# The low half of h of eight steps made by POOL, ahead of POOL's attention work of the next step

## The edit

POOL makes `hl` of the steps 14 to 21 with the same instruction, on 128 x 256 numbers, at the start of its list for the next step: behind its ticks of the step itself and ahead of those of the next. DVE leaves these eight out. Waits on the shared count `h_split` keep the order where the two engines hand over, and in `multiply`, before DVE writes `h_t` again.

```diff
+SPLIT_POOL = range(14, 22)
...
# POOL
+            def split_h(s):
+                k, w = s % 2, width(s)
+                pool.wait_ge(F.hh_ready, s + 1)
+                pool.wait_ge(F.h_split, s)
+                ops.tensor_tensor(hl[:, k, 0:w], h_t[:, k, 0:w], hh[:, k, 0:w].bitcast(F32), ALU.subtract
+                                  ).then_inc(F.h_split, 1)
...
             for s in range(STEPS):
+                if s - 1 in SPLIT_POOL:
+                    split_h(s - 1)
                 if s in START:
                     tick1(START[s], 0)
                 for k, n in beside(s, 0):
...
# DVE
             def multiply(s):
                 k, w = s % 2, width(s)
                 dve.wait_ge(F.u_done, ups(s))
+                if s - 2 in SPLIT_POOL:
+                    dve.wait_ge(F.h_split, s - 1)
...
             def split_h(s):
                 k, w = s % 2, width(s)
                 dve.wait_ge(F.hh_ready, s + 1)
+                if s - 1 in SPLIT_POOL:
+                    dve.wait_ge(F.h_split, s)
...
             for s in range(STEPS):
...
-                if s:
+                if s and s - 1 not in SPLIT_POOL:
                     split_h(s - 1)
```

## What the kernel has to compute

```python
def _L0_ffn_ref(x, wq_gate, s_gate, wq_up, s_up, wq_down, s_down):
    def _qlinear(x, wq, scale):
        W = (wq.astype(jnp.float32) - ZERO_POINT) * scale[:, None]
        return jnp.einsum('bsd,hd->bsh', x, W)
    gate = jax.nn.silu(_qlinear(x, wq_gate, s_gate))
    up = _qlinear(x, wq_up, s_up)
    return _qlinear(gate * up, wq_down, s_down)
...
x = x + tanh(g_xattn[0]) * _L0_xattn_ref(_layernorm(x), ctx_512, ctx_512)
x = x + tanh(g_ffn[0]) * _L0_ffn_ref(_layernorm(x), ...)
x = x + tanh(g_xattn[1]) * _L1_xattn_ref(_layernorm(x), ctx_512, ctx_512, L1_xattn_Wc, L1_xattn_bc)
x = x + tanh(g_ffn[1]) * _L1_ffn_ref(_layernorm(x), ...)
```

## Baseline

| | |
|---|---|
| median of 3 runs | 408.1 us (406.76 to 408.58) |
| the profiled execution, its time and its span | 406.6 us, 404.4 us |
| PE busy | 378.4 us, 94% of the span |
| DVE busy | 297.4 us, 74% |
| ACT busy | 222.9 us, 55% |
| POOL busy | 184.2 us, 46% |
| granted TensorE clock | full throughout |
| PE busy from 105 to 120 us | 12.99 of 15 us |
| PE busy from 120 to 135, 135 to 150, 150 to 165 us | 14.15, 13.22, 13.30 of 15 us |
| PE busy from 195 to 210 us | 14.92 of 15 us |

### Profiler output for the unedited kernel

The page is one execution under the profiler, slowest core; times in us unless marked ns, Lnnn a source line. Parts: engine busy times, 40 slices in busy tenths (PEclk is TensorE's granted clock), DMA queues, the critical chain, the costliest instruction groups (busy, mean ns, idle before and its releaser), DMA issues.

```text
span 404.4 us, 6924 instructions
## 1 busy us (share of the span) xinstructions
PE 378.4 (94%) x2266; PEld 329.1 (81%) x2266; DVE 297.4 (74%) x604; ACT 222.9 (55%) x447; POOL 184.2 (46%) x207
## 2 busy tenths in 40 slices
PE   6798899999989898799999999999999999999996
PEld 5687789999879887678788878888878888888885
DVE  6789688798788866777677767676877666676674
ACT  4789876567756554655645454444454444444521
POOL 5988444513663112656434255553344344453520
PEclk9999999999999999999999999999999999999999
DMA  5911101110001000222222221222242352323101
GB/s 129 313 33 51 51 17 46 52 46 0 2 7 21 19 10 2 79 79 79 79 78 56 75 80 39 79 79 78 80 116 78 92 158 78 117 80 101 57 0 52
DMA packets 20786, 27.16 MB, mean 67 GB/s; under 512 B 10896, under 2 KB 13584, under 8 KB 20752
## 3 DMA queue, kind: packets, MB, share of 16 engines
q1 hardware_dynamic: 20480, 26.47, 22.5%
q10 hardware_dynamic: 272, 0.26, 0.2%
HBM read 24.36 MB, written 1.05 MB: 63 GB/s over the span
## 4 chain that ended last, share of the span: by engine, by line
PE 55%; issue 2%; DVE 2%; POOL 1%; ACT 1%; DVEq 0%; ACTq 0%; POOLq 0%
PE bank L1355 16%; PE bank L1357 15%; PE bank L1356 15%; PE bank L1252 1%; PE bank L1275 1%; PE bank L1233 1%; PE bank L1479 1%; PE bank L1213 1%; POOL wl L587 1%; PE bank L1444 1%; DVE h_t L1059 0%; DVE t_t L1042 0%; DVE hl L1064 0%; PE bank L1191 0%; ACT wts L688 0%
## 5 line engine op out<-in xcount | busy, mean ns | idle before, releaser
L587 POOL TENSOR_TENSOR wl<-wraw,wh 128x768 fp32r<-128x768 f32 x48 | 88.8, 1850 | 101.1 <-DVE hl L1064 97.9
L1355 PE MATMUL bank<-xh,wh 128*128 128x512 f32 (+1 forms) x280 | 105.4, 377 | 2.6 <-DVE t_t L1035 2.3
L1357 PE MATMUL bank<-xh,wl 128*128 128x512 f32 (+1 forms) x280 | 99.9, 357 | 0.0
L1356 PE MATMUL bank<-xl,wh 128*128 128x512 f32 (+1 forms) x280 | 99.8, 357 | 0.0
L688 ACT ACTIVATE hh<-h_t 128x512 fp32r<-128x512 f32 (+1 forms) x72 | 40.3, 559 | 87.0 <-DVE h_t L1059 77.0
L1064 DVE TENSOR_TENSOR hl<-h_t,hh 128x512 fp32r<-128x512 f32 (+1 forms) x72 | 45.6, 633 | 23.9 <-ACT hh L688 23.8
L1035 DVE SCALAR_TENSOR_TENSOR t_t<-s_t,bank 128x512 f32<-128x512 f32 (+1 forms) x72 | 42.9, 595 | 25.8 <-ACT s_t L832 25.5
L1355 PEld LDWEIGHTS bank<-xh,wh 128*128 128x128 f32 x280 | 52.8, 189 | 10.7 <-issue 2.8
L1357 PEld LDWEIGHTS bank<-xh,wl 128*128 128x128 f32 x280 | 52.7, 188 | 7.9
L1356 PEld LDWEIGHTS bank<-xl,wh 128*128 128x128 f32 x280 | 52.9, 189 | 6.9
L1252 PEld LDWEIGHTS bank<-vbd,pts 128*128 128x128 f32 x384 | 48.9, 191 | 2.6
(11 more groups left out here) (121 smaller groups left out, 578.1 us busy)
## 6 DMA issues: line engine op xcount, KB each, us to landing
wraw<-w SPq DMA_DIRECT2D x54, 384.0 KB, 3.0
kbd<-khl SPq DMA_DIRECT2D x80, 8.0 KB
kbd<-khl SPq DMA_DIRECT2D x40, 16.0 KB
x<-x_in SPq DMA_DIRECT2D x2, 256.0 KB, 3.6
ctx_v<-ctx_in SPq DMA_DIRECT2D x2, 256.0 KB, 6.2
x<-x_in SPq DMA_DIRECT2D x1, 512.0 KB, 5.7
ot<-sel_in SPq DMA_DIRECT2D x1, 512.0 KB, 5.1
out<-x SPq DMA_DIRECT2D x4, 128.0 KB, 3.1
```

Source lines behind the costliest of these rows:

```text
L587: ops.tensor_tensor(wl[:, slot, :], src, wh[:, slot, :].bitcast(F32), ALU.subtract).then_inc(F.w_split, 1)
L1355: nc.tensor.matmul(o, wh[:, slot, w_sl], rh, start=first, stop=False, skip_group_check=reopened)
L1356: nc.tensor.matmul(o, wh[:, slot, w_sl], rl, start=False, stop=False, skip_group_check=reopened)
L1357: return nc.tensor.matmul(o, wl[:, slot, w_sl], rh, start=False, stop=stop, skip_group_check=reopened)
```

## Measured

Change in run time: +0.5%.

| | before | changed |
|---|---|---|
| median | 407.35 us (10 runs, 406.32 to 408.58) | 409.51 us (10 runs, 408.29 to 409.91) |
| profiled execution, its span | 406.6 us, 404.4 us | 409.42 us, 407.6 us |
| mean granted TensorE clock in it | 1.0 | 0.996 |
| DVE busy | 297.4 us | 293.2 us |
| POOL busy | 184.2 us | 189.1 us |

The ratio of the times is 1.005, with a 95% interval of 1.0035 to 1.0066: slower by about 2 us. Every kernel, the one before included, fell into two groups of executions about 1.4 us apart, one with a mean granted clock of 0.998 or more and one with mostly 0.991 to 0.996.

The account below looks back on a forecast made before the run. From 120 to 165 us PE and DVE wait in turn; behind that PE is the limit. The sum 1.15 + 0.45 + 0.6 - 0.35, about 1.9 us slower, took 408.1 to 410.0 us, range 408.0 to 411.5 us.

Parts of the forecast that it names:

- Step 14, the key parts: POOL's key parts run until 122.66, `hl` is ready about 123.45, product started at 122.29: PE loses about 1.15 us.
- Step 16: `hl` leaves DVE's unbroken run ending in `dt_`; PE's 1.06 us wait should shrink by about 0.35 us.
- Step 19: POOL's `xb` ends at 155.18, so `hl` comes about 155.95 instead of before 155.51: 0.45 us lost.
- Step 20: POOL's `nmr` ends at 160.05; `hl` lands about 161.3, against a product at 160.25 already 0.45 late: 0.6 us more.
- Little is absorbed: PE's later waits hang on DVE and ACT work that PE itself released, so little of the loss is absorbed.
- Only one `hl` lay on PE's path: Of DVE's eight subtractions, about 0.41 us each, only one seems on PE's path; the others precede DVE idling for PE.

## Review

### Why the prediction was right

The main cause: POOL makes `hl` of step s behind the rest of its work for step s, and in three of the eight steps (14, 19 and 20) that work ends too late, so PE stands waiting 0.78, 0.63 and 0.28 us at the down products one step later, those of steps 15, 20 and 21. Nothing behind absorbs it. Moving these three forward in POOL's list, with all eight still on POOL, turned the loss into a gain: 405.77 us against 406.44 us before at the same clock, where the change as it stands took 408.14 against 406.27 us, 1.87 us more. The forecast was 410.0 us, 1.9 us above the 408.1 us of the first three runs before; the median is 409.51 us, 2.16 us above the 407.35 us of ten runs before.

Step by step (the lag is how much later a product of PE starts than the same one in the kernel before):

- *Step 14, the key parts, 1.15 us lost.* POOL's key parts (it spreads the keys for the next scores) ended at 122.5 us and `hl` at 123.20, and the down product began at 123.26 in place of 122.29. The scores behind it, which DVE and PE then pass on to one another, were 1.07 us late (124.43 against 123.36), 1.03 beyond the 0.04 us by which the two traces differ ahead of the change. The term was 0.1 us too large, as the key parts took 2.04 us where they had taken 2.22 beside DVE's `hl` of that step. With step 14 alone on POOL the kernel took 0.84 us more than before (1.0 us by span).
- *Step 16, 0.35 us won.* Without `hl` in DVE's unbroken run, PE's wait for `dt_` (the scores less their maxima) fell from 1.06 to 0.73 us. Right. With only the five steps on POOL in which it is free (15 to 18 and 21) the kernel took 0.35 us less than before.
- *Step 19, 0.45 us lost behind POOL's `xb`.* The lag grew from 0.75 us (154.42 against 153.67, at the product just ahead) to 1.15 us, 0.40 us.
- *Step 20, 0.6 us lost behind the reciprocal deviation and `nmr`.* The lag grew by 0.45 us, to 1.60, so this term was 0.15 us too large. Then another 0.2 us came up to the down product of step 23, which the sum had at nothing. One half of it is that behind PE's wait the first matmul takes 0.39 us in place of 0.28, and the next starts 0.1 us later. The other half is the added wait in `multiply`: DVE starts `h_t` 0.61 us after `t_t` where it was 0.50 us, and at step 22 PE waits for that `h_t` (0.30 us against 0.19). With steps 19 and 20 alone on POOL the lag was 1.08 us at PE's product of `wts` and `sel` near 174 us (the spread product).
- *Little is absorbed.* Right: from the down product of step 23 the lag stays at 1.8 us to the spread product at 174.4 us, and at like clock the whole execution was 1.87 us longer.
- *Only one `hl` lay on PE's path.* This was wrong, though it did not reach the sum. In the kernel before, PE waited 0.22 us for DVE's `hl` of step 19 too, as that took 0.98 us instead of 0.41 us beside POOL's `xb`. The change lost it again behind POOL's `xb`; with `hl` of steps 14, 19 and 20 moved forward in POOL's list, the stretch from the product at 153.67 us to that at 158.99 us fell from 5.32 to 4.85 us (it was 5.72 us in the change).

The terms as measured are 1.03 - 0.33 + 0.40 + 0.45 + 0.2, or 1.75 us, against 1.9 us. That the sum came so near is in part luck: its three losses were 0.3 us too large together, and the missing 0.2 us made up for most of it. The medians differ by 2.16 us, 0.3 more than the 1.87 us at like clock. What fits is the share of executions in which a drop of TensorE's clock cost its 1.4 us: judged by time, 5 of 10 before and 9 of 10 after; in a second series it was 11 of 16 and 5 of 11. The share went the other way there, so I take it for chance; the runs are too few to show it.

### What to carry to other kernels

An idle engine is free only at moments. When work is moved to it, find in the trace when its input is ready, what its own list holds just then, and when the consumer wants the result; the averages (POOL idle half of the span, DVE relieved of 3 us) said faster. Where the list is in the way, try the place in the list before giving the move up: the same eight instructions cost 1.9 us with three of them behind POOL's other work and won 0.7 us with these three ahead of it.

### What the runs showed of the hardware

**DVE and POOL shut each other out.** `hl` reads two tensors from SBUF. The timelines of the kernel before and, behind it, of a kernel in which POOL made `hl` of steps 15 to 18 and 21 only, near step 19:

```profile
154.44 0.74 POOL L626 TENSOR_TENSOR xb<-x,bcb 128x256 f32<-128x256 f32 x1
154.48 0.98 DVE L1064 TENSOR_TENSOR hl<-h_t,hh 128x256 fp32r<-128x256 f32 x1
```

```profile
154.33 1.01 POOL L628 TENSOR_TENSOR xb<-x,bcb 128x256 f32<-128x256 f32 x1
154.36 0.39 DVE L1079 TENSOR_TENSOR hl<-h_t,hh 128x256 fp32r<-128x256 f32 x1
```

In the first DVE took 0.98 us in place of 0.41, in the second POOL took 1.01 in place of 0.74; each time the two were started within 0.04 us of each other. In the first case PE then waited for `hl`, in the second it did not: from the product at 153.67 us to that at 158.99 us PE needed 5.32 us in the first and 4.84 us in the second (153.56 to 158.40). The same shows at step 14 of the kernel before: DVE's `hl` took 0.91 us beside POOL's key parts, and these took 2.22 us beside it and 2.04 us without it in the changed kernel.

```profile
120.85 0.91 DVE L1064 TENSOR_TENSOR hl<-h_t,hh 128x256 fp32r<-128x256 f32 x1 [0.48 <-ACT hh L688]
```

Where DVE took one of its inputs from a bank of PE instead, there was no clash: in the changed kernel DVE's `t_t` at 155.22 us took 0.39 us and POOL's `xb` at 155.19 us its usual 0.74. The Trainium skill, page "SBUF — State Buffer", sections "Who interferes with whom" and "SBUF: two separate sides", has it that a DVE instruction with two SBUF inputs and a GpSimd instruction that reads SBUF hold a shared port in turn, and that whoever is first has it for the whole instruction. The traces agree that one is held up while the other runs at its usual length; which of the two was first could not be told from starts 0.03 us apart, since in the second fence POOL's start is the earlier and POOL is the one that was stretched.

**A drop of TensorE's clock.** Windows of the changed kernel (busy time of each engine, granted clock, DMA share and GB/s):

```profile
172.50:175.00 2.50, 0.60 (x3) 0.55 (x4) 1.26 (x3) 1.76 (x4) 2.42 (x3) 1.00 0.01 3
175.00:177.50 2.50, 2.50 (x11) 1.96 (x9) 1.37 (x2) 1.00 (x2) 0.14 (x1) 0.56 0.52 152
177.50:180.00 2.50, 2.50 (x11) 2.05 (x10) 2.04 (x4) 0.85 (x2) 0.70 (x1) 0.76 0.04 11
```

PE had been idle 1.98 us ahead of its product of `wts` and `sel` at 174.40 (the spread product); then the granted clock was at its lower level (1.2 GHz) for parts of the next two windows. From the spread product to the query transposes it took 6.49 us (174.40 to 180.89), and 5.23 us in the kernel before (172.60 to 177.83), whose profiled execution kept the full clock: 1.26 us. In another profiled execution of the changed kernel the same stretch, behind the same idle time, kept the full clock and took 5.26 us (174.55 to 179.81). One such drop is two thirds of the 1.87 us that the change cost, so differences of a few tenths of a per cent are best compared among executions of like clock.
